# A four-layer graph network on 8 cores: the pieces of its first two layers and of its attention in another order

## The diff under test

The lists of pieces of GpSimd, ScalarE, VectorE and TensorE are put in a new order in the first two layers, in the attention and at the end. The pieces themselves and their instructions stay, and so does the gated unit between. One wait is added: since a score may now be asked for ahead of the transposes that free its place in the ring, `masked` itself waits for them. The diff is cut to its core.

```diff
--- before.py
+++ after.py
@@ -414,34 +414,34 @@
 
             constants()
             degree_roots()
+            w4_sum()
             squares(0, 0)
             squares(0, 1)
-            w4_sum()
             all_squares(0)
+            row_norms(0)
             w3_sum()
-            row_norms(0)
             w3_less_w4()
             rstd_of(0, 0, 0)
-            x1_norm(0, 0)
             rstd_of(0, 0, 1)
-            x1_norm(0, 1)
             w5_sum()
             w1_low()
+            x1_norm(0, 0)
+            x1_norm(0, 1)
+            squares(1, 0)
             plus_bias(0, 0)
-            squares(1, 0)
             squares(1, 1)
+            all_squares(1)
             plus_bias(0, 1)
-            all_squares(1)
+            rstd_of(1, 0, 0)
             row_norms(1)
-            rstd_of(1, 0, 0)
             rstd_of(1, 0, 1)
             rstd_of(0, 1, 0)
+            rstd_of(0, 1, 1)
             x1_norm(1, 0)
-            rstd_of(0, 1, 1)
             x1_norm(1, 1)
             plus_bias(1, 0)
+            plus_bias(1, 1)
             wq_scaled()
-            plus_bias(1, 1)
             rstd_of(1, 1, 0)
             rstd_of(1, 1, 1)
             direct_low("wk")
...
@@ -665,38 +665,38 @@
             y_hi(1, 0)
             y_hi(1, 1)
             adjacency(0)
+            gate_weights("w4")
             adjacency(1)
-            gate_weights("w4")
+            w1_hi()
             adj_low_sum(0)
             adj_low_sum(1)
             centred_squares(0, 0, 0)
             centred_squares(0, 0, 1)
-            w1_hi()
+            x1s_hi(0, 0)
+            rel_hi(1, 0)
             gate_weights("wd")
-            x1s_hi(0, 0)
-            gate_weights("u3")
...
@@ -790,61 +790,61 @@
             exponential(7)
             prob_copy(0)
             exponential(8)
+            prob_copy(1)
             exponential(9)
-            prob_copy(1)
             exponential(10)
-            exponential(11)
             x3T_hi(1, 0)
             prob_copy(2)
+            exponential(11)
             exponential(12)
             exponential(13)
             prob_copy(3)
+            x3T_hi(1, 1)
             exponential(14)
+            prob_copy(4)
             exponential(15)
-            x3T_hi(1, 1)
-            prob_copy(4)
             exponential(16)
             exponential(17)
             prob_copy(5)
             exponential(18)
-            exponential(19)
             qk_hi(1, 0)
             prob_copy(6)
+            exponential(19)
+            prob_copy(7)
...
@@ -1124,6 +1124,8 @@
                 b, gr, e, pair = place(g)
                 if s == 0:
                     dve.wait_ge(mask_r, NT)
+                if s >= RING:
+                    dve.wait_ge(pt_ps, 2 * ((s - RING) // 2) + 2)
                 dve.wait_ge(sc_ps, s + 1)
                 settle(dve)
                 nc.vector.tensor_tensor_reduce(
...
@@ -1171,74 +1173,74 @@
                     TS(xg[b][:, s], xg[b][:, s], mv[:, b, 3, s, 0:1], rstd[:, b, 3, s:s + 1],
                        ALU.subtract, ALU.mult).then_inc(x4_r[b], 1)
 
+            xT_lo(0, 0)
             g0_lo()
+            xT_lo(0, 1)
             wv0_lo()
-            xT_lo(0, 0)
-            xT_lo(0, 1)
-            values_lo(0, 0)
             y_lo(0, 0)
             y_lo(0, 1)
+            xT_lo(1, 0)
+            xT_lo(1, 1)
+            values_lo(0, 0)
             values_lo(0, 1)
+            degrees()
             rel_of(0, 0)
-            xT_lo(1, 0)
-            degrees()
-            xT_lo(1, 1)
+            degree_roots()
             rel_of(0, 1)
             rel_lo(0, 0)
             rel_lo(0, 1)
-            degree_roots()
             y_lo(1, 0)
             y_lo(1, 1)
             adjacency_low(0)
+            squares_copy(0)
             adjacency_low(1)
-            squares_copy(0)
             mean_0(0, 0)
             mean_0(0, 1)
+            low_flag()
+            gate_weights("w4")
             squared_sums(0, 0, 0)
-            low_flag()
-            scaled_x1(0, 0)
             squared_sums(0, 0, 1)
             flag_copy()
+            scaled_x1(0, 0)
             rel_of(1, 0)
-            gate_weights("w4")
             x1s_lo(0, 0)
+            rel_of(1, 1)
             scaled_x1(0, 1)
-            rel_of(1, 1)
+            rel_lo(1, 0)
             x1s_lo(0, 1)
-            rel_lo(1, 0)
+            values_lo(1, 0)
             rel_lo(1, 1)
-            values_lo(1, 0)
             values_lo(1, 1)
             gate_weights("wd")
             t_lo(0, 0)
+            bias_columns()
+            t_lo(0, 1)
             gate_weights("u3")
-            t_lo(0, 1)
+            mean_1(0, 0)
             bias_rows()
+            squared_sums(1, 0, 0)
             gate_weights("w5")
-            bias_columns()
-            gate_weights("u5")
-            mean_1(0, 0)
             squares_copy(1)
             mean_1(0, 1)
-            squared_sums(1, 0, 0)
-            mean_0(1, 0)
-            squared_sums(1, 0, 1)
             norm_1(0, 0)
             const_row()
-            squared_sums(0, 1, 0)
+            squared_sums(1, 0, 1)
+            mean_0(1, 0)
             norm_1(0, 1)
             x2_lo(0, 0)
+            squared_sums(0, 1, 0)
+            x2_lo(0, 1)
             mean_0(1, 1)
-            x2_lo(0, 1)
+            h_lo(0, 0, 0)
+            gate_weights("u5")
+            h_lo(0, 0, 1)
+            squared_sums(0, 1, 1)
+            a_lo(0, 0, 0)
             scaled_x1(1, 0)
-            h_lo(0, 0, 0)
...
@@ -1324,156 +1326,156 @@
             qk_lo(0, 0)
             qk_lo(0, 1)
             qk_lo(0, 2)
+            x3_add(1, 0)
+            x3_add(1, 1)
             qk_lo(0, 3)
             masked(0)
             masked(1)
-            x3_add(1, 0)
-            x3_add(1, 1)
             masked(2)
+            x3_variance(1, 0)
+            x3_variance(1, 1)
+            inverted(0)
             masked(3)
-            x3_variance(1, 0)
-            inverted(0)
             masked(4)
             masked(5)
-            x3_variance(1, 1)
             inverted(1)
             masked(6)
             masked(7)
+            masked(8)
             x3_norm(1, 0)
             x3_norm(1, 1)
             inverted(2)
-            masked(8)
             masked(9)
-            inverted(3)
             prob_copy(0)
             masked(10)
             masked(11)
+            inverted(3)
             inverted(4)
             prob_copy(1)
             masked(12)
+            x3T_lo(1, 0)
             masked(13)
-            x3T_lo(1, 0)
-            inverted(5)
             prob_copy(2)
             masked(14)
             masked(15)
+            inverted(5)
             inverted(6)
+            masked(16)
             prob_copy(3)
-            masked(16)
+            x3T_lo(1, 1)
             masked(17)
...
@@ -1481,8 +1483,8 @@
             x4_add(1, 0)
             x4_variance(1, 0)
             x4_add(1, 1)
+            x4_norm(1, 0)
             x4_variance(1, 1)
-            x4_norm(1, 0)
             x4_norm(1, 1)
 
         @block.tensor
...
@@ -1787,9 +1789,9 @@
             busy(14)
             y_high(0, 0)
             y_high(0, 1)
-            values_0(0, 0)
             y_low(0, 0)
             y_low(0, 1)
+            values_0(0, 0)
             values_0(0, 1)
             gram(0, 0)
             gram(0, 1)
...
@@ -1798,29 +1800,29 @@
             y_high(1, 0)
             y_high(1, 1)
             y_low(1, 0)
-            y_low(1, 1)
             o_of(0, 0)
             o_of(0, 1)
+            y_low(1, 1)
             o_of(0, 2)
+            squares(0)
             o_of(0, 3)
-            squares(0)
             gram(1, 0)
             gram(1, 1)
+            flag()
             gram(1, 2)
             gram(1, 3)
-            flag()
-            lo_words = flag_value()
             values_0(1, 0)
             values_0(1, 1)
+            lo_words = flag_value()
             t_of(0)
             o_of(1, 0)
+            o_of(1, 1)
             o1_of(0, 0)
-            o_of(1, 1)
             o1_of(0, 1)
             squares(1)
+            const_row()
             o_of(1, 2)
             o_of(1, 3)
-            const_row()
             first_hT(0, 0)
             first_hT(0, 1)
             a_of(0, 0)
...
@@ -1914,98 +1916,98 @@
             hn_of(1, 2, 1)
             score(0)
             score(1)
+            score(2)
             v_of(0, 0)
-            score(2)
+            v_of(0, 1)
             score(3)
-            v_of(0, 1)
             score(4)
             score(5)
             score(6)
             score(7)
             score(8)
             score(9)
+            score(10)
             probs_T(0, 0)
+            score(11)
+            score(12)
             probs_T(0, 1)
-            score(10)
-            score(11)
             probs_T(1, 0)
+            x3T_of(1, 0)
+            score(13)
             probs_T(1, 1)
-            score(12)
-            score(13)
-            x3T_of(1, 0)
             probs_T(2, 0)
```

(218 more changed lines are left out.)

21 lines of the change are left out of this document (10 added, 11 removed).

## What the kernel has to compute

```python
x = ln(x + L0(x))   # rel = adj.T * (q @ k.T); rel /= norm over rows; rel @ v
x = ln(x + L1(x))   # (D^-1/2 adj D^-1/2) @ (x @ weight) + bias
x = ln(x + L2(x))   # three steps of a gated unit:
#   a = adj @ h; z = sigmoid([a,a] w3 + h u3); r = sigmoid([a,a] w4 + h u3)
#   hv = tanh([a,a] w5 + (r*h) u5); h = (1-z)*h + z*hv
x = ln(x + L3(x))   # attention with 8 heads of 32, scores masked by adj, softmax, Wo
```

## Baseline

| | |
|---|---|
| time, median of 3 runs | 300.65 us (300.18 to 313.52) |
| the profiled execution, its own time | 300.94 us |
| its span | 299.1 us (slowest of 8 cores, 297.0 to 299.1) |
| TensorE matmul (PE) busy | 276.6 us, 92% |
| VectorE (DVE) busy | 219.9 us, 74% |
| ScalarE (ACT) busy | 162.8 us, 54% |
| GpSimd (POOL) busy | 113.7 us, 38% |

### Profiler output for the unedited kernel

One profiled execution on the slowest core, in us unless ns is written; L12 is line 12 of the kernel. 1 busy time (PEld: TensorE's weight loads), 2 busy tenths in 40 slices (PEclk: granted clock), 3 DMA queues, 4 the chain that ended last, 5 costly groups with the idle time before them and its releaser, 6 DMA issues.

```text
span 299.1 us, 4800 instructions; the slowest of 8 cores (297.0 to 299.1 us)
## 1 busy us (share of the span) xinstructions
PE 276.6 (92%) x1644; PEld 222.4 (74%) x1644; DVE 219.9 (74%) x512; ACT 162.8 (54%) x347; POOL 113.7 (38%) x137
## 2 busy tenths in 40 slices
PE   7999959688999999999999999999689999999990
PEld 7989848586888888887888887776576777666670
DVE  0369869959486847886356848978998988999665
ACT  1387467228236734273322722537797898999410
POOL 1006769933832009200000002004779654766441
PEclk9999978959999999999999999999699999999998
DMA  6998210000000000000000000058660751920012
GB/s 151 324 330 250 60 46 3 0 2 0 0 2 0 1 2 1 0 0 2 0 0 0 2 0 0 0 118 176 136 138 0 159 126 31 197 59 3 0 43 99
DMA packets 7944, 18.41 MB, mean 62 GB/s; under 512 B 1520, under 2 KB 1776, under 8 KB 7664
## 3 DMA queue, kind: packets, MB, share of 16 engines
q1 hardware_dynamic: 7920, 18.10, 23.6%
HBM read 8.66 MB, written 1.05 MB: 32 GB/s over the span
## 4 chain that ended last, share of the span: by engine, by line
PE 73%; DVE 11%; POOL 8%; issue 4%; ACT 2%; POOLq 0%; DVEq 0%; ACTq 0%
PE ps L1494 14%; PE ps L1496 13%; PE ps L1495 13%; PE ps L1753 9%; PE ps L1517 9%; PE ps L1770 4%; PE ps L1741 3%; POOL xn L352 3%; PE ps L1539 2%; DVE sc L1129 1%; PE ps L1690 1%; POOL fa L332 1%; POOL rstd L344 1%; POOL xn L359 1%; DVE ra L1007 1%
## 5 line engine op out<-in xcount | busy, mean ns | idle before, releaser
L405 POOL TENSOR_SCALAR sc<-sc,rsum 128x512 f32<-128x512 f32 x64 | 43.7, 697 | 23.3 <-DVE rsum L1135 23.3
L344 POOL TENSOR_TENSOR rstd<-veps,mhalf 128x2 f32<-128x2 f32 x16 | 11.8, 738 | 105.0 <-DVE veps L1096 93.0
L632 ACT ACTIVATE sc<-sc,nmax 128x512 f32<-128x512 f32 x64 | 45.7, 719 | 1.9 <-DVE nmax L1129 1.9
L1129 DVE CUSTOM_DVE_ANT_0 sc<-ps,mask 128x512 f32<-128x512 f32 x64 | 41.6, 683 | 1.5 <-PE ps L1496 1.5
L1753 PE MATMUL ps<-ident,sc 128*128 128x128 f32 x256 | 37.1, 286 | 3.7 <-DVE fa L1141 1.6
L1753 PEld LDWEIGHTS ps<-ident,sc 128*128 128x128 f32 x256 | 29.1, 145 | 14.2 <-issue 7.6
L1517 PE MATMUL ps<-adjT,ra 128*128 128x512 f32 x128 | 31.9, 402 | 0.4 <-DVE ra L1059 0.4
L1517 PEld LDWEIGHTS ps<-adjT,ra 128*128 128x128 f32 x128 | 24.2, 192 | 6.7 <-DVE ra L1059 0.9
L987 DVE TENSOR_TENSOR ra<-ps,ra 128x512 fp32r<-128x512 f32 x20 | 13.5, 688 | 20.3 <-ACT ra L555 20.1
L555 ACT CAST ra<-ps 128x512 fp32r<-128x512 f32 x20 | 11.4, 585 | 23.5 <-PE ps L1517 23.5
L1494 PE MATMUL ps<-ra 128*128 128x256 f32 (+2 forms) x56 | 19.9, 360 | 0.0
(11 more groups left out here) (197 smaller groups left out, 714.9 us busy)
## 6 DMA issues: line engine op xcount, KB each, us to landing
ra<-ra SPq DMA_DIRECT2D x32, 128.0 KB, 2.4
adjT<-ra SPq DMA_DIRECT2D x32, 128.0 KB, 2.4
sc<-in_w_T SPq DMA_DIRECT2D x3, 512.0 KB, 14.6
adj_n<-in_adj SPq DMA_DIRECT2D x1, 1024.0 KB, 9.8
fa<-in_x SPq DMA_DIRECT2D x2, 512.0 KB, 15.5
mask<-in_adj_T SPq DMA_DIRECT2D x1, 1024.0 KB, 17.8
mask<-in_qkv SPq DMA_DIRECT2D x1, 768.0 KB, 4.3
out<-xn SPq DMA_DIRECT2D x3, 256.0 KB, 2.1
```

The lines of the kernel that those rows point to most:

```text
L344: pool.tensor_tensor(rstd[:, b, k, half(c)], veps[:, b, k, half(c)], mhalf[:, 0:2], ALU.pow).then_inc(ln_r[b], 1)
L405: pool.tensor_scalar(SC[:, s % RING], SC[:, s % RING], rsum[:, s:s + 1], 1.0, ALU.mult, ALU.mult).then_inc(nrm, 1)
L632: nc.scalar.activation(SC[:, s % RING], SC[:, s % RING], ACT.Exp, bias=nmax[:, s:s + 1], scale=-1.0, accum_out=esum[:, s:s + 1]).then_inc( ...
L1129: nc.vector.tensor_tensor_reduce(out=SC[:, s % RING], in0=ps[:, scores_of(g) + u], in1=mask[:, 2 * pair + u], scale=-1.0, scalar=3.0e38, o ...
```

## A guess before measuring

The prediction took small steps of the other engines, not TensorE, to bound the first two layers, and VectorE to limit the attention. 300.65 - 6.5 (first two layers) - 1 (attention) + 0.5 (tail) = 293.7 us, range 289.5 to 298.5.

## Measured

New time over old: 0.9556, so faster.

Three runs of the changed kernel took 286.8, 287.5 and 287.8 us; runs in which the cores of a die showed a lower clock are left out, here and below. The ratio to the kernel before is 0.9556, with a 95% interval of 0.9517 to 0.9595, which is 13.3 us. The forecast was 293.7 us with a range from 289.5, so the kernel came out faster than the whole range.

What follows compares the result with a forecast made beforehand.

Steps and rivals of the forecast that it cites:

- both main terms: First two layers: half of some 13 us back, 6.5 us; attention: order alone frees perhaps 1 us.
- 0.5 lost at the end: Tail: one normalization is put ahead of the last variance, which costs 0.5 us.
- this cause: First two layers: GpSimd ran x1_norm halves (3.35 and 4.90 us) before a root, sums and squares; now those come first.
- The step that failed first: First two layers: at most some 13 us to be had from TensorE's waits and lowered clock; half expected, 6.5 us.
- TensorE's gaps: First two layers: waits of 2.8 us (masked gram product), 2.5 us (summed squares), 1.5 us (w1's low half); 6.8 us in all.
- the clock lost behind them: TensorE, 40 to 60 and 60 to 80 us: granted clock averages 0.83, 3.4 us of full clock lost in each.
- The step that failed second: Attention, 210 to 220 us: TensorE idle 2.24 us, 3.4 us lost to clock, VectorE 93% busy; order frees perhaps 1 us.
- The gated unit passed the earlier start on: From 80 us until the attention TensorE is busy throughout, so an earlier start is passed on.
- The danger that was named: Attention: regrouped scores and transposes make new waits, TensorE at half clock another 15 us; costs 7.5 us, ending at 301.2 us.

## Looking back

### Why the prediction was wrong: the direction held, both main terms were too small

The new order of the first two layers and of the attention made the kernel 13.3 us faster (ratio 0.9556), where 7 us were forecast: 6.5 in the first two layers, 1 in the attention, and 0.5 lost at the end.

**The main cause: GpSimd's queue held the first two layers.** In the kernel before, GpSimd took the root of the second half of batch 0 5.2 us after that of the first (43.55 and 38.35 us), since a norm that no other engine waited for stood between them; after, 1.0 us. The squares of batch 1 reached TensorE at 60.9 us before and at 53.4 after (the slowest core of each, as in all that is read from traces here unless medians are named). The forecast named this cause. With only the first two layers reordered the kernel gained 9.0 us. With the lists of ScalarE, VectorE and TensorE new and GpSimd's as before it gained nothing (ratio 1.0024), and with GpSimd's alone new it gained 3 us. With GpSimd's, ScalarE's and VectorE's new it gained 5.1 us, and TensorE's gave the last 3.9. So nothing comes without GpSimd's list, and the others then use what it frees; whether as much hangs on VectorE's list was not tried. Not one step of this can be put down to a single list with a fixed price: two new lists (GpSimd's and VectorE's) showed no more than one. There VectorE waited 2.9 us for casts that ScalarE still had in the old place, which is the likely reason.

**The step that failed first: the size of that term.** The forecast added TensorE's gaps (6.8 us) and the clock lost behind them (3.4 us twice), called some 13 us the most, and took half, 6.5. It measured 9.0. The half was a guess, and the sum was built on the engine that waits. With products that nothing reads put into two of the gaps, and nothing reordered, TensorE's granted clock was 1.00 where it had been 0.59 and 0.56. The first of these stretches brought TensorE no sooner to what follows, since it waited behind it for GpSimd's half of w1 as before; the second came out 2.7 us shorter, of which the overlong fill took 1.8 back, and the kernel took 301.9 us against 300.9. So of the two 3.4 us one was not to be had by itself. Both were also read from the slowest core, where the granted clock averaged 0.66 from 40 to 50 and from 60 to 70 us; on five of the eight cores it was 0.83 in both stretches, and these took 297.0 to 298.1 us against its 299.1. The Trainium skill ("TensorE: Matmul & The Clock Gate", What's actually happening) says that the clock follows how busy the engine has been; this trace agrees, with 1.00 where the gaps were filled. With the new order the clock did come back, but together with the waits on GpSimd: up to the first transposes of the gated unit TensorE's idle time fell from 9.1 to 5.1 us, and its busy time for the same 332 matmuls from 59.6 to 55.2. What comes near the measured size is GpSimd's queue: the second root 4.2 us sooner after the first, and the squares of batch 1 at TensorE 7.5 us earlier, which is most of the 9.0. These numbers are of the trace after; that they could have been had ahead of it is not shown.

**The step that failed second: the attention.** The forecast gave it 1 us, since VectorE was 93% busy from 210 to 220 us and order alone would free little. With only the attention reordered the kernel gained 4.2 us. What came off is waiting of TensorE: from the first to the last probability transposes it was idle for 4.3 us before and for 0.7 after, where the forecast had looked at ten microseconds with 2.24 us of it. VectorE stays as busy in the first 9.4 us from the first probability transposes (9.28 us, 8.80 before), but works on other pieces: TensorE issues 51 matmuls in that stretch instead of 30. So a nearly full engine was no bound here, as what it does first could be changed. The variances of batch 1 now end 3 us ahead of the first probability transposes (195.4 against 198.6 us), where the second ended behind them before (208.4 against 207.6), and scores stand ahead of transposes on TensorE. Both sides are needed: behind the new first two layers, TensorE's list alone made the kernel some 3 us slower than the old attention, and the other three lists alone brought no gain (some 1.5 us slower, with intervals that overlap). What each single move in the four lists is worth was not tried.

**What held.** The gated unit passed the earlier start on (9.3 us ahead of it, 9.1 behind it). The tail gave back 0.4 us (14.3 us before and 14.7 after, from the start of the last probability transposes to the end of the profiled spans, medians of the cores), where 0.5 was forecast. The danger that was named, new waits in the attention from regrouped scores, is real, but it costs time mainly where TensorE's list is changed without the others': there TensorE stood 3.4 us at scores whose banks VectorE had not masked yet. In the whole change the waits at scores came to 1.1 us, against 0.6 before.

### What to carry to other kernels

Where lists of several engines are reordered, look for the gain on the queue that the chain of waits runs through, by how much sooner its first needed result comes, and not in the gaps and the lowered clock of the engine that waits for it alone. Before a lowered clock is counted as a loss, look at what the engine waits for behind the stretch: here one of two such stretches was free. A nearly full VectorE did not bound here what the order brought on TensorE: look at what the waiting engine waits for over the whole stage. A new order on one engine is to be judged only together with the orders that it must agree with; alone it cost 3 us here where the whole brings 4.

### What the runs showed of the hardware

In these traces VectorE and GpSimd stretch each other. The two subtractions of the adjacency's low half on VectorE, with the GpSimd rows of the same time, before:

```profile
28.61 1.30 POOL L370 TENSOR_TENSOR sc<-sc 128x512 f32<-128x512 f32 x1
29.87 1.29 POOL L336 TENSOR_TENSOR fa<-fa 128x512 f32<-128x512 f32 x1
29.90 4.56 DVE L933 TENSOR_TENSOR adjT<-mask,adjT 128x1024 fp32r<-128x1024 f32 x2
31.12 2.26 POOL L374 TENSOR_TENSOR sc<-sc 128x512 f32<-128x512 f32 x1
```

and after:

```profile
28.43 1.30 POOL L336 TENSOR_TENSOR fa<-fa 128x512 f32<-128x512 f32 x1
29.92 1.23 DVE L933 TENSOR_TENSOR adjT<-mask,adjT 128x1024 fp32r<-128x1024 f32 x1 [0.26 <-ACT adjT L524]
31.30 1.02 POOL L340 TENSOR_TENSOR rnorm<-ssq,mhalf 128x4 f32<-128x4 f32 x1 [1.57 <-DVE ssq L1011]
31.38 1.22 DVE L933 TENSOR_TENSOR adjT<-mask,adjT 128x1024 fp32r<-128x1024 f32 x1 [0.17 <-ACT adjT L524]
```

The same two instructions took 4.56 us beside GpSimd's additions and 2.45 us (1.23 + 1.22) with little beside them, and so on all eight cores. With GpSimd's list alone new and VectorE's order as before, the first, beside a GpSimd addition, took 2.02 us and the second, with none beside it, 1.21 (core 2). GpSimd shows the other side: its addition at L374 took 2.26 us beside them and 1.47 after the change, and a norm of one shape took between 1.22 and 3.69 us before. The Trainium skill ("SBUF — State Buffer", Who interferes with whom) says that a VectorE instruction with two SBUF inputs contends with a GpSimd instruction that reads SBUF, and that what the two share is an exclusive lock. The rows fit that: VectorE's first subtraction starts with the addition at L336 and takes about as much longer (1.1 us) as that addition lasts (1.29). So an order also decides which of the two engines' instructions meet, and 2.1 us of VectorE's time in the first two layers went in that way; how much of it reached the end was not measured by itself.
